# Cross-attention over 12,544 keys: the value matmuls of a head group issued in two halves, one step apart

### What is the reference?

```python
x = x + _L1_xattn_ref(ctx_1024, ctx_1024, _layernorm(x, axis=-1), fside_SxS2_0, fside_BxS2_0, ...)

def _L1_xattn_ref(K_in, V_in, Q_in, mask_attn, mask_pad, Wk, bk, Wv, bv, Wq, bq, Wo, bo):
    K = (K_in @ Wk + bk).reshape(b, l, NH, DK).transpose(0, 2, 1, 3)
    V = (V_in @ Wv + bv).reshape(b, l, NH, DK).transpose(0, 2, 1, 3)
    Q = (Q_in @ Wq + bq).reshape(b, lp, NH, DK).transpose(0, 2, 1, 3)
    KQ = jnp.einsum('bhld,bhpd->bhlp', K, Q) / np.float32(np.sqrt(DK))
    KQ = KQ + mask_pad.reshape(b, 1, l, 1)
    KQ = KQ + mask_attn.T.reshape(1, 1, l, lp)
    alpha = jax.nn.softmax(KQ, axis=2)
    O = jnp.einsum('bhlp,bhld->bhpd', alpha, V)
    O = O.transpose(0, 2, 1, 3).reshape(b, lp, NH * DK)
    return O @ Wo + bo
```

### What does the change do?

The value matmuls of a group sum over four tiles of 128 keys, with four heads in each: 16 pairs of tile and head, 32 recorded matmuls. They are split: the first two tiles are issued at the step where all four were before, the last two one step later, behind that step's scores and transposes. PSUM is accumulated over both parts, and the signal that the group is done is given at the second.

```diff
-VALUE_LAG = 9
+VALUE_LAGS = (9, 10)
...
-            def values(b, odd, g):
+            def values(b, odd, g, half):
 
                 nk = keys(b)
-                if g == 0:
+                nt = nk // P // 2
+                if half == 0 and g == 0:
                     e.wait_ge(sem("proj_copied"), (b + 1) * 4)
-                    if not (isinstance(b, int) and b == 0):
-                        e.wait_ge(sem("oT_copied"), b)
+                if half == 0 and g == 0 and not (isinstance(b, int) and b == 0):
+                    e.wait_ge(sem("oT_copied"), b)
                 last_of = {copied(h): h for h in range(4 * g, 4 * g + 4)}
-                for h in last_of.values():
+                for h in last_of.values() if half == 0 else ():
                     e.wait_ge(sem(copied(h)), copies(b, h))
-                for t in range(nk // P):
+                for t in range(half * nt, half * nt + nt):
                     for s in range(4):
                         h = 4 * g + s
                         i = e.matmul(p_oT[VW * s:VW * s + VW, g * P:(g + 1) * P], v[:, odd, t, h, :],
                                      probT[:, h % PT_RING, t * P:(t + 1) * P], start=t == 0, stop=t == nk // P - 1)
-                i.then_inc(sem("valued"), 1)
+                if half == 1:
+                    i.then_inc(sem("valued"), 1)
...
-                at = lagging(b, odd, step, VALUE_LAG)
-                if at and at[2] % 4 == 0:
-                    values(at[0], at[1], at[2] // 4)
+                for half, lag in enumerate(VALUE_LAGS):
+                    at = lagging(b, odd, step, lag)
+                    if at and at[2] % 4 == 0:
+                        values(at[0], at[1], at[2] // 4, half)
```

### What did one profiled run look like?

One profiled execution on the slowest core, in us unless ns is written; L12 is line 12 of the kernel. 1 busy time (PEld: TensorE's weight loads), 2 busy tenths in 40 slices (PEclk: granted clock), 3 DMA queues, 4 the chain that ended last, 5 costly groups with the idle time before them and its releaser, 6 DMA issues. The chain is left out here.

```text
span 2433.2 us, 68865 instructions
## 1 busy us (share of the span) xinstructions
PE 2259.0 (93%) x26863; PEld 1881.0 (77%) x26863; DVE 1679.0 (69%) x4021; ACT 1501.0 (62%) x3044; POOL 413.1 (17%) x353
## 2 busy tenths in 40 slices
PE   7999999988999999999786999999977999999968
PEld 5888888776777777777665788888865888888758
DVE  5777777636888888888663777777745777777632
ACT  3666666624777777777533566666642666666621
POOL 3221122002221212120002222221002212222000
PEclk8999999998999999999898999999987999999979
DMA  6667776375344443532135666667615776666435
GB/s 134 117 122 126 125 119 116 52 224 144 98 119 105 110 115 100 129 93 67 46 128 128 122 117 117 117 119 123 93 50 120 129 125 116 119 122 120 64 112 192
DMA packets 152462, 279.63 MB, mean 115 GB/s; under 512 B 32829, under 2 KB 72079, under 8 KB 152219
## 3 DMA queue, kind: packets, MB, share of 16 engines
q1 hardware_dynamic: 148842, 272.18, 54.5%
q10 hardware_dynamic: 3376, 4.03, 0.7%
HBM read 120.94 MB, written 0.33 MB: 50 GB/s over the span
## 5 line engine op out<-in xcount | busy, mean ns | idle before, releaser
L1148 DVE TENSOR_REDUCE L2x_tops<-L2x_m_bank 128x1 f32<-128x448 f32 x448 | 262.5, 618 | 127.1 <-PE L2x_m_bank L912 124.9
L1148 DVE TENSOR_REDUCE L0x_tops<-L0x_m_bank 128x1 f32<-128x448 f32 x448 | 262.5, 618 | 127.1 <-PE L0x_m_bank L912 124.9
L1148 DVE TENSOR_REDUCE L3x_tops<-L3x_m_bank 128x1 f32<-128x448 f32 x448 | 262.6, 618 | 125.4 <-PE L3x_m_bank L912 123.3
L453 ACT ACTIVATE L1x_prob<-L1x_p_s,L1x_neg_max 128x512 f32<-128x512 f32 (+1 forms) x400 | 275.5, 689 | 111.8 <-DVE L1x_neg_max L564 110.1
L559 DVE CUSTOM_DVE_ANT_0 L1x_p_s<-L1x_p_s,L1x_mask 128x512 f32<-128x512 f32 (+1 forms) x400 | 273.5, 684 | 26.6 <-PE L1x_p_s L321 20.1
L1047 ACT ACTIVATE L0x_prob<-L0x_s_bank 128x512 f32<-128x512 f32 x448 | 219.4, 542 | 88.5 <-PE L0x_s_bank L923 87.2
L1047 ACT ACTIVATE L2x_prob<-L2x_s_bank 128x512 f32<-128x512 f32 x448 | 219.4, 542 | 87.4 <-PE L2x_s_bank L923 86.1
L1047 ACT ACTIVATE L3x_prob<-L3x_s_bank 128x512 f32<-128x512 f32 x448 | 219.4, 542 | 87.4 <-PE L3x_s_bank L923 85.8
L330 PE MATMUL L1x_p_t<-net_ident,L1x_prob 128*128 128x128 f32 x1568 | 242.1, 276 | 25.8 <-ACT L1x_probT L175 25.0
L330 PEld LDWEIGHTS L1x_p_t<-net_ident,L1x_prob 128*128 128x128 f32 x1568 | 190.3, 141 | 74.0 <-ACT L1x_probT L175 37.0
L321 PE MATMUL L1x_p_s<-L1x_k_stack,L1x_q_stack 96*128 96x512 f32 (+1 forms) x400 | 181.9, 456 | 1.9 <-DVE L1x_q_stack L543 1.9
(11 more groups left out here) (767 smaller groups left out, 4554.6 us busy)
## 6 DMA issues: line engine op xcount, KB each, us to landing
L0x_k_stack<-L0x_kT SPq DMA_DIRECT2D x333, 112.0 KB, 4.0
L2x_k_stack<-L2x_kT SPq DMA_DIRECT2D x333, 112.0 KB, 4.0
L3x_k_stack<-L3x_kT SPq DMA_DIRECT2D x333, 112.0 KB, 4.0
L1x_k_stack<-L1x_kT SPq DMA_DIRECT2D x288, 128.0 KB, 2.4
L3f_w<-in_L_ffn_w SPq DMA_DIRECT2D x16, 1024.0 KB, 8.0
L0f_w<-in_L_ffn_w SPq DMA_DIRECT2D x48, 256.0 KB, 5.7
L1x_ctx<-in_ctxT SPq DMA_DIRECT2D x24, 512.0 KB, 4.0
L0x_ctx<-in_ctxT SPq DMA_DIRECT2D x13, 896.0 KB, 6.6
```

What stands on the lines that cost most here:

```text
L453: e.activation(prob[:, h % P_RING, 0:nk], p_s[h % S_RING][:, 0:nk], ACT.Exp, bias=neg_max[:, odd, h:h + 1]).then_inc(sem("exped"), 1)
L1148: e.tensor_reduce(tops[:, b % 2, h, half:half + 1], m_bank[n % RING][:, 0:HALF], AX, ALU.max).then_inc(sem("m_free"), 1)
```

### How fast was the old version?

| | |
|---|---|
| time, median of 3 runs | 2438.01 us (2434.95 to 2443.11) |
| the profiled execution | 2434.95 us |
| its span in the trace | 2433.2 us |
| its mean granted TensorE clock | 0.964 of full speed |
| layer 1's cross-attention, steady part | about 595 to 1170 us of the span |
| there, of 575.0 us: TensorE, VectorE, ScalarE, GpSimd busy | 542.6, 500.5, 441.9, 103.4 us |
| there, granted clock | 1.00 |

### What did the forecast say?

VectorE was taken to pace the stage, with no engine saturated. A gain of 5 to 7 us at step 1 less 2 to 3 us for extra entries gave about 3 us faster: 2434 us, range 2420 to 2446.

### What happened to the run time?

The edit cost 0.52% of the run time.

| | before | after |
|---|---|---|
| median of 9 runs | 2441.30 us | 2452.24 us |
| ratio, 95% interval | | 1.0052 [1.0034, 1.0072] |
| profiled execution: span | 2433.2 us | 2448.8 us |
| first to last masked maximum of the stage | 583.9 us | 592.6 us |
| length of a block, mean of blocks 1 to 22 | 23.69 us | 24.10 us |

The kernel got slower by about 11 us. The stage accounts for 8.7 us in the two traces; the rest of these two executions differs by 7 us more, in code that the change doesn't touch, and with an interval of 8 to 18 us for the whole no more can be read from it.

The account below looks back on a forecast made before the run.

Parts of the forecast that it names:

- What bounds the stage: Layer 1 cross-attention, some 575 us and 25 blocks: no engine is saturated, but VectorE paces it, waiting 25.9 us for scores.
- The gain at step 1: Key projection at step 1 starts 0.54 us earlier; 13 blocks x 0.35 to 0.54 give 5 to 7 us.
- TensorE's limit: At step 1, TensorE can give back only its own gap of 0.35 us before the transposes, of 0.54 us moved.
- The price of an entry: Second entry into the value matmuls: issue gap of 0.17 us each, about 0.1 us x 25 = 2 to 3 us lost.
- the sum of TensorE's work up to the scores of heads 15 and 0 is unchanged: At steps 15 and 0, VectorE waits for scores behind the projections; TensorE's work up to there was taken as unchanged.
- How many of the four entries count: Of four second entries per block, only the one at steps 13 and 14 lies where VectorE waits for TensorE.
- The way it could end slower: Second entries and new order delay TensorE at four places, GpSimd's subtraction meets VectorE worse: 0.4 us per block, 2448 us.

### Why was the prediction wrong?

Forecast was 3 us faster, within 2420 to 2446 us; the kernel became 11 us slower, 2452.24 us against 2441.30, ratio 1.0052 [1.0034, 1.0072].

A block is 512 keys and 16 steps, one for each head; step h is timed here from the start of VectorE's masked maximum of head h to that of head h+1.

**Main cause.** Each time TensorE goes from 128-column weight blocks to the 32-column blocks of the value matmuls and back, it loses about 0.33 us: the trace has 0.17 us idle ahead of the value weights and 0.20 us ahead of what follows. The change doubles these round trips, from four to eight a block. With only the group of steps 13 and 14 split, the kernel already took 1.0044 [1.0020, 1.0068] times as long, and the wait for the scores of head 15 made VectorE's step 14 longer by 0.34 us; a block of the changed kernel lost 0.41 us in all. With full-width value matmuls (three of four heads' probabilities left out) the same split cost nothing: step 14 took 1.13 us whole and 1.12 us split, and the kernel was no slower, 2425.2 against 2435.4 us. The Trainium skill, TensorEngine Tiling (Array Packing), section Key Properties, says: "Changing tiling mode (not just tile) drains the TensorE". The traces agree in that each way in and out costs some 0.33 us. Whether it is the width of the weight block or the four column positions isn't shown, as the full-width kernels changed both.

**What bounds the stage: right.** VectorE paces it and waits for TensorE at few places. Where TensorE had slack, as at steps 5 and 6, an extra round trip cost nothing.

**The gain at step 1: right.** With half of the value matmuls out of its way, the key projection was to end earlier and bring 0.35 to 0.54 us in each of 13 blocks, 5 to 7 us. Before, 13 of blocks 1 to 23 had VectorE waiting for the keys' high part; after, 12 had, and each took 0.45 us less over steps 0 and 1 (4.55 us for 5.00), 12 x 0.45 = 5.4 us. That is about what half a group costs without the way in and out, 16 x 0.028 us, and more than the 0.35 us that the forecast took for TensorE's limit. The wait for the high part fell from 13.9 to 8.0 us. With only that group split, the block was 0.16 us shorter, though the time, 1.0000 [0.9977, 1.0022], doesn't show it.

**The price of an entry: the step that failed.** The trace of the kernel before read "0.17 us, issue" ahead of the value weights, and the sum took 0.1 us for each extra entry. Measured it is over three times that: TensorE's steps 13 to 15 took 4.75 us with one entry, 5.11 with two, 5.44 with three. The gap behind the value matmuls, 0.20 us, stood on the next row of the weight loads and was left out. With it fell the sentence that the sum of TensorE's work up to the scores of heads 15 and 0 is unchanged.

**How many of the four entries count: also wrong.** Only that of steps 13 and 14 was put on the path. The one at steps 9 and 10 reached VectorE too, behind the double value projection of step 11: step 11 grew by 0.17 us, and TensorE's idle time of 0.22 us at step 13, for a transposed copy, was gone. The second half at step 2 took 0.11 us at step 4. Together 24 x (0.34 + 0.17 + 0.11) = 15 us lost, against 24 x 0.23 = 5.5 us gained over steps 0 and 1: 9.4 us net, where the stage grew by 8.7 us in the trace. Forecast were 2 to 3 us lost.

Step 11 and step 4 aren't entries alone. With whole groups moved one step later, so no extra entries, they grew by 0.39 and 0.33 us while step 14 stayed at 1.29 us. With full-width matmuls they didn't grow under the split, so for half the work and no round trip the move is free there; how much of the 0.17 and 0.11 us is placement stays open.

**The way it could end slower: half right.** It named the extra entries delaying TensorE at all four places, 0.4 us a block and 2448 us. A block grew by 0.41 us, but the agreement is partly luck: it is 0.62 us lost at three places, none at the fourth, less 0.23 us gained. It also named GpSimd's subtraction meeting VectorE at a worse moment; that isn't seen, as the small minimum was held 31.1 us over the stage before and 31.9 us after.

### What carries over to other kernels?

Smaller pieces smooth a pipeline only if the break is free: count the idle time on both sides of a group of instructions, ahead of it and ahead of what follows, and pay it again for each extra piece. On an engine that feeds the pacing one, a few tenths of a us went unseen in the slack places and showed in full behind the projection of step 14, so a split is worth trying at one place by itself, not at all four. Here the split at steps 1 and 2 by itself was harmless (1.0000 times as long), and that at steps 13 and 14 by itself made most of the loss (1.0044).

### What did the runs show of the hardware?

Going from 128-column weights to 32-column weights in four column positions and back costs TensorE a fixed 0.32 us or so at the full granted clock: steps with 8, 16 and 32 recorded value matmuls cost 0.54, 0.77 and 1.21 us more than one with none, while with 128-column weights 4 and 8 cost 0.45 and 0.89 us, with nothing fixed. And an added cost on one engine need not lengthen the whole by as much. With the group of steps 13 and 14 in three parts instead of two, TensorE needed 0.33 us more over steps 13 to 15, but the block grew by 0.07 us only. Of VectorE's waits over the stage, those for scores grew from 24.8 to 29.3 us and that for the keys' high part from 14.3 to 25.2 us, while GpSimd's subtraction held its small minimum for 16.4 us instead of 31.6.
